# A graph layer with an edge maximum: window positions found without transfers, direct indices for step 0, and the edge weight's share on DVE

## The diff under test

Three parts. The thresholds are compared in four groups ahead of the first scan; PE gets the list's rows at the cuts and counts the edges below each threshold as one row, so no position passes through DRAM. The indices of step 0 are loaded from the inputs into `gi` by two DMAs. The weight is broadcast to all partitions (`wb`), and DVE adds weight times its column of W1 (`w1w`) to `pXdH`, writing `h0`, which the ReLU reads.

```diff
@@ TensorE
             def message_hidden(i, u):
                 step = R * i + u
-                pe.wait_ge(aux_in[u], 32 * (i + 1))
                 pe.wait_ge(xdT_ok, step + 1)
-                nc.tensor.matmul(pXdH[:, :], wc9[:, :], w9[:, u, :], start=True, stop=False)
-                nc.tensor.matmul(pXdH[:, :], w1b[:, :], xdT[:, :], start=False, stop=False)
+                nc.tensor.matmul(pXdH[:, :], w1b[:, :], xdT[:, :], start=True, stop=False)
...
-                if isinstance(i, int) and R * i + u == 1:
-                    cuts()
...
             transpose_edges(0, 0)
+            for g in range(len(CUTS)):
+                cut_tiles(g)
+                if g > 0:
+                    count_edges(g - 1)
+            count_edges(len(CUTS) - 1)
+            def cut_tiles(g):
+                pe.wait_ge(where_ok, g + 1)
+                n = CUTS[g].stop - CUTS[g].start
+                for c in range(CH):
+                    last = nc.tensor.matmul(cut_banks[g][:, 0:n], du[:, c, :], where[:, c, CUTS[g]],
+                                            start=(c == 0), stop=(c == CH - 1))
+                last.then_inc(cut_done, 1)
+            def count_edges(g):
+                pe.wait_ge(below_ok, g + 1)
...
+                for c in range(CH):
+                    nc.tensor.matmul(row, tally[:, 0:1], head[:, c, CUTS[g]], start=(c == 0), stop=False)
+                nc.tensor.matmul(row, tally[:, 1:2], below[:, CUTS[g]], start=False, stop=True).then_inc(tallied, 1)
@@ SyncE
-                sp.dma_start(w9[0:9, u].rearrange("q (t l) -> q t l", l=P),
-                             wpart_d[ds(step * G, G)].rearrange("t c a l -> (c a) t l")).then_inc(aux_in[u], 16)
+                sp.dma_start(wb[:, u], ws_d[ds(step * EB, EB)].rearrange("(a e) -> a e", a=1)
+                             .broadcast_to([P, EB])).then_inc(aux_in[u], 16)
...
-                    sp.dma_start(pos_d.rearrange("(p q) -> p q", q=KQ), at_thr[:, :]).then_inc(pos_out, 16)
-                    sp.wait_ge(pos_out, 16)
-                    sp.dma_start(pos[0:1, :], pos_d.rearrange("(a k) -> a k", a=1)).then_inc(pos_in, 16)
@@ ScalarE
+            for k, a in ((0, src), (1, dst)):
+                act.dma_start(gi[:, 0, k, :], a[0:EB].rearrange("(g p) -> p g", p=P),
+                              allow_slow_non_contiguous=True).then_inc(gi_in, 16)
...
-                act.wait_ge(e_h1, R * i + u + 1)
-                nc.scalar.activation(h1[:, :], pXdH[:, :], ACT.Relu, bias=b1c[:, :]).then_inc(h1_ok, 1)
+                act.wait_ge(h0_ok, R * i + u + 1)
+                nc.scalar.activation(h1[:, :], h0[:, :], ACT.Relu, bias=b1c[:, :]).then_inc(h1_ok, 1)
@@ VectorE
+                def compare(g):
+                    ks = CUTS[g]
+                    for c in range(CH):
+                        link(nc.vector.tensor_scalar(head[:, c, ks], thr_i[:, ks], du[:, c, 0:1], None, ALU.is_gt))
+                        last = nc.vector.scalar_tensor_tensor(out=where[:, c, ks], in0=thr_i[:, ks],
+                                                              scalar=nextf[:, c:c + 1], in1=head[:, c, ks],
+                                                              op0=ALU.is_le, op1=ALU.mult)
+                    last.then_inc(where_ok, 1)
+                def lower(g):
+                    dve.wait_ge(cut_done, g + 1)
+                    ks = CUTS[g]
+                    nc.vector.tensor_tensor(below[:, ks], cut_banks[g][:, 0:ks.stop - ks.start], thr_i[:, ks],
+                                            ALU.is_lt).then_inc(below_ok, 1)
...
+            def weigh(i, u):
+                step = R * i + u
+                dve.wait_ge(aux_in[u], 32 * (i + 1))
+                dve.wait_ge(e_h1, step + 1)
+                if reused(i) or step > 0:
+                    dve.wait_ge(h1_ok, step)
+                nc.vector.scalar_tensor_tensor(out=h0[:, :], in0=wb[:, u, :], scalar=w1w[:, 0:1], in1=pXdH[:, :],
+                                               op0=ALU.mult, op1=ALU.add).then_inc(h0_ok, 1)
...
-                if isinstance(i, int) and R * i + u < 3:
-                    (locate, positions, windows)[u]()
...
                     normalise(*node, 0)
                     residual(*node, 1)
+                if real(*edge_next):
+                    weigh(*edge_next)
                 if real(*node_next):
                     match(*node_next, 1)
...
+            locate()
+            dve.wait_ge(weights_in, 16 * NW)
+            weigh(0, 0)
             run(dve, iteration)
```

More of the change, by code:

```diff
@@ L42, in build @@
     SEEN = 2 * EB
+    CUTS = tuple(slice(k, min(k + 2 * P, KN)) for k in range(0, KN, 2 * P))
     with ExitStack() as ctx:
@@ L51, in build @@
         mask_d = nc.dram_tensor("mask_d", (EP + 1,), bf16).ap()
-        wpart_d = nc.dram_tensor("wpart_d", (CH * P, 3, 3, P), bf16).ap()
-        part_d = nc.dram_tensor("part_d", (3, 2, D), bf16).ap()
+        ws_d = nc.dram_tensor("ws_d", (EP,), f32).ap()
+        part_d = nc.dram_tensor("part_d", (3, D), bf16).ap()
         src_d, dst_d = (nc.dram_tensor(n, (E, 1), i32).ap() for n in ("src_d", "dst_d"))
@@ L56, in build @@
         agu_d = nc.dram_tensor("agu_d", (ROWS, PITCH), f32).ap()
-        pos_d = nc.dram_tensor("pos_d", (KN,), f32).ap()
         w1a, w1b, w2 = sb("w1a", [P, D]), sb("w1b", [P, D]), sb("w2", [P, D])
@@ L64, in build @@
         ident = sb("ident", [P, P])
-        row2 = sb("row2", [1, 2, D])
-        part2 = sb("part2", [1, 3, 2, D], bf16)
-        wc9 = sb("wc9", [P, D], bf16)
+        row2 = sb("row2", [1, D])
+        part2 = sb("part2", [1, 3, D], bf16)
+        w1w = sb("w1w", [P, 1])
         c23 = sb("c23", [P, G * D], bf16)
@@ L77, in build @@
         maskr = sb("maskr", [P, CH, P], bf16)
-        wp = sb("wp", [P, CH, 3, P], bf16)
         ends_t = sb("ends_t", [P, 2, CH * P], i32)
         ld_t = sb("ld_t", [P, CH * P])
-        thr_i = sb("thr_i", [P, KQ, P], i32)
-        thr = sb("thr", [P, KQ * P])
-        thrc_i, thrc, at_thr = sb("thrc_i", [P, KQ], i32), sb("thrc", [P, KQ]), sb("at_thr", [P, KQ])
+        thr_i = sb("thr_i", [P, KN], i32)
+        shift = sb("shift", [P, KN - (KQ - 1) * P])
         base_i, base_f = sb("base_i", [P, STEPS], i32), sb("base_f", [P, STEPS])
         node_i, node_f = sb("node_i", [P, J, P], i32), sb("node_f", [P, J, P])
-        du = sb("du", [P, CH, P + 1])
-        end_i = sb("end_i", [P, CH], i32)
+        du = sb("du", [P, CH, P])
         nextf = sb("nextf", [P, CH])
-        below = sb("below", [P, P])
-        bound_i, bound = sb("bound_i", [1, STEPS + 15, J], i32), sb("bound", [1, KN])
+        head = sb("head", [P, CH, KN], bf16)
+        below = sb("below", [P, KN], bf16)
+        tally = sb("tally", [P, 2], bf16)
+        bound_i = sb("bound_i", [1, STEPS + 15, J], i32)
         pos = sb("pos", [1, KN])
-        win = sb("win", [1, KN])
+        gap = sb("gap", [1, KN])
         win_i = sb("win_i", [1, KN], i32)
@@ L126, in build @@
         mk = sb("mk", [P, R, EB], bf16)
-        w9 = sb("w9", [P, R, EB], bf16)
+        wb = sb("wb", [P, R, EB])
         agu = sb("agu", [P, R, G, D + 4])
-        xsT, xdT, h1 = (sb(n, [P, EB]) for n in ("xsT", "xdT", "h1"))
+        xsT, xdT, h0, h1 = (sb(n, [P, EB]) for n in ("xsT", "xdT", "h0", "h1"))
         agg = sb("agg", [P, 2, EB])
@@ L154, in build @@
         pZn = [bank("pZn0"), bank("pZn1")]
+        cut_banks = pZn + [pHn, pXn]
         padded = sem("padded")
@@ L180, in build @@
         win_in = [[sem(f"win_in{k}_{h}") for h in range(2)] for k in range(R)]
+        gi_in = sem("gi_in")
         gi_ok = sem("gi_ok")
@@ L189, in build @@
         xsT_ok, xdT_ok = sem("xsT_ok"), sem("xdT_ok")
-        h1_ok = sem("h1_ok")
+        h0_ok, h1_ok = sem("h0_ok"), sem("h1_ok")
         agg_ok = sem("agg_ok")
@@ L217, in build @@
         cut_done = sem("cut_done")
-        pos_ok = sem("pos_ok")
-        pos_out = sem("pos_out")
-        pos_in = sem("pos_in")
+        below_ok = sem("below_ok")
+        tallied = sem("tallied")
         win_ok = sem("win_ok")
@@ L228, in build @@
         late_out = sem("late_out")
-        NW = 9
+        NW = 10
         def at(i, u, d):
@@ L275, in load_edges, with first_indices @@
                 load_list(wrow[:, :, :].bitcast(i32), weight, E, weight_done)
+            def first_indices(src, dst, done):
+                for k, a in ((0, src), (1, dst)):
+                    sp.dma_start(gi[:, 0, k, :], a[0:EB].rearrange("(g p) -> p g", p=P),
+                                 allow_slow_non_contiguous=True).then_inc(done, 16)
             sp.wait_ge(padded, 1)
             load_edges(src, dst, edge_weight.bitcast(i32), dst_in, src_in, edge_weight_in)
-            sp.dma_start(row2[0:1, 0, :], W1[2 * D:2 * D + 1, :]).then_inc(rows_in, 16)
-            sp.dma_start(row2[0:1, 1, :], c2.rearrange("(a d) -> a d", a=1)).then_inc(rows_in, 16)
+            sp.dma_start(row2[0:1, :], c2.rearrange("(a d) -> a d", a=1)).then_inc(rows_in, 16)
```

(129 more changed lines are left out.)

## The program it belongs to

```python
msg_in = concatenate([h[src], h[dst], w[:, None]], axis=1)      # 257 columns
msg = relu(msg_in @ W1 + b1) @ W2 + b2
agg = segment_max(msg, dst, num_segments=n)
agg = where((deg > 0)[:, None], agg, 0)
upd = relu(concatenate([h, agg], axis=1) @ U1 + c1) @ U2 + c2
x = layernorm(x + upd)
```

## Where the time went without the edit

| what | value |
|---|---|
| time, median of 3 | 1180.98 us |
| the profiled execution: its time, its span | 1181.45 us, 1179.6 us |
| busy: PE, DVE, ScalarE, GpSimd | 1106.2, 944.7, 585.8, 775.8 us |
| chain that ended last: PE, DVE | 91%, 3% |
| 600 to 900 us: PE, DVE busy | 298.58, 252.47 us of 300 |
| 600 to 900 us: share of DMA engines busy, rate | 0.79, 224 GB/s |
| 15 to 30 us: PE, DVE busy | 5.39, 3.65 us of 15 |
| residual add on DVE, 128x512 from PSUM, mean of one | 688 ns |
| ReLU of the edges on ScalarE, 128x512, mean of one | 687 ns |

### One profiled run, no edit

The page is one execution under the profiler, slowest core; times in us unless marked ns, Lnnn a source line. Parts: engine busy times, 40 slices in busy tenths (PEclk is TensorE's granted clock), DMA queues, the critical chain, the costliest instruction groups (busy, mean ns, idle before and its releaser), DMA issues.

```text
span 1179.6 us, 27771 instructions
## 1 busy us (share of the span) xinstructions
PE 1106.2 (94%) x6733; PEld 854.8 (72%) x6832; DVE 944.7 (80%) x3311; ACT 585.8 (50%) x1276; POOL 775.8 (66%) x799
## 2 busy tenths in 40 slices
PE   2579999999999999999999999999999999999972
PEld 1457777777777777777777777777777777777762
DVE  3468888888888888888888888888888888888884
ACT  1145555555555555555555555555555555555531
POOL 6777777777776676776777776766766767764000
PEclk9899999999999999999999999999999999999997
DMA  5158787878877877777878778778778787787551
GB/s 167 47 149 220 230 225 231 235 220 232 240 214 228 238 208 231 225 219 234 219 219 237 219 222 236 213 226 233 224 220 233 214 232 221 222 234 211 167 166 57
DMA packets 266765, 248.36 MB, mean 211 GB/s; under 512 B 37163, under 2 KB 204102, under 8 KB 266735
## 3 DMA queue, kind: packets, MB, share of 16 engines
q1 hardware_dynamic: 187789, 169.39, 49.7%
q0 software_dynamic: 25088, 51.43, 15.9%
q10 hardware_dynamic: 53858, 27.21, 8.0%
HBM read 169.50 MB, written 78.41 MB: 210 GB/s over the span
## 4 chain that ended last, share of the span: by engine, by line
PE 91%; DVE 3%; DMA 1%; issue 1%; ACT 1%; SPq 1%; POOL 0%; ACTq 0%; DVEq 0%
PE pZn L631 16%; PE pHn L618 14%; PE pHn L615 14%; PE pAU L608 7%; PE pM L599 7%; PE pXdH L593 7%; PE pXdH L595 7%; PE pXn L585 7%; PE pXs L576 4%; PE pXdH L576 4%; PE pXdH L592 2%; PE pZn L629 2%; PE pZn L568 1%; DMA agw<-agu_d 1%; DMA agu_d<-agu 0%
## 5 line engine op out<-in xcount | busy, mean ns | idle before, releaser
L438 POOL DMA_INDIRECT xs<-in_x_dram,gi x392 | 376.8, 961 | 182.5 <-issue 111.6
L438 POOL DMA_INDIRECT xd<-in_x_dram,gi x392 | 391.9, 1000 | 119.6 <-issue 118.0
L618 PEld LDWEIGHTS pHn<-lm,agw 128*128 128x128 f32 x1568 | 206.8, 192 | 94.1 <-issue 94.1
L975 DVE TENSOR_SCALAR on<-on,mv,rstd 128x128 f32<-128x128 f32 x784 | 226.7, 366 | 7.1
L719 ACT ACTIVATE hn<-pHn,c1c 128x512 f32<-128x512 f32 x196 | 134.7, 687 | 167.5 <-PE pHn L618 164.1
L631 PE MATMUL pZn<-u,hn 128*128 128x128 f32 x1568 | 206.6, 275 | 8.8 <-ACT hn L719 3.9
L631 PEld LDWEIGHTS pZn<-u,hn 128*128 128x128 f32 x1568 | 206.0, 192 | 7.2
L618 PE MATMUL pHn<-lm,agw 128*128 128x128 f32 x1568 | 207.5, 275 | 0.0
L615 PE MATMUL pHn<-xnT,u1a 128*128 128x512 f32 x392 | 201.3, 595 | 0.0
L956 DVE TENSOR_TENSOR on<-pZn,xn 128x512 f32<-128x512 f32 x196 | 134.8, 688 | 72.1 <-PE pZn L631 70.7
L933 DVE TENSOR_TENSOR_SCAN agg<-mk,agg,pM 128x512 f32<-128x512 bf16 x97 | 124.1, 1280 | 74.1 <-PE pM L599 74.1
(11 more groups left out here) (102 smaller groups left out, 1085.3 us busy)
## 6 DMA issues: line engine op xcount, KB each, us to landing
agw<-agu_d SPq DMA_DIRECT2D x784, 64.5 KB
xn<-in_x_dram SPq DMA_DIRECT2D x98, 512.0 KB, 5.6
out_dram<-on SPq DMA_DIRECT2D x97, 512.0 KB
agu_d<-agu ACTq DMA_DIRECT2D x98, 258.0 KB
mk<-mask_d SPq DMA_DIRECT2D x98, 128.0 KB
xs<-in_x_dram,gi POOLq DMA_INDIRECT x392
xd<-in_x_dram,gi POOLq DMA_INDIRECT x392
w<-wpart_d SPq DMA_DIRECT2D x98, 9.0 KB
```

What stands on the lines that cost most here:

```text
L438: pool.indirect_dma_start(rows[:, u, j, :], None, x[:, :], bass.IndirectOffsetOnAxis(ap=gi[:, u, k, j:j + 1], axis=0)).then_inc(gathered[u ...
L618: last = nc.tensor.matmul(pHn[:, :].rearrange("p (g j q) -> p j g q", j=G, q=P // G)[:, j], agw[:, u, b * G + j, 0:D], lm[:, b * G + j, :] ...
L975: last = nc.vector.tensor_scalar(z[:, g, :], z[:, g, :], mv[:, b, g, 0:1], rstd[:, b, g:g + 1], ALU.subtract, ALU.mult)
```

## Measured

The kernel now needs 1.5% less time.

The changed kernel takes 1162.08 us, the median of 4 runs (1161.64 to 1163.21), against 1180.55 us (4 runs, 1180.01 to 1181.06) for the kernel before in the same comparison: a ratio of 0.9845, 95% interval 0.9828 to 0.9862. It is 18.5 us faster. The profiled execution has a span of 1161.5 us, against 1179.6.

A forecast was written before the change was run, and what follows sets the result against it. TensorE (PE) was taken to bound the kernel away from its ends. From 1181 us, 15 us off in the full steps and 12 us at the start gave 1154 us, range 1141 to 1172 us in 8 cases of 10.

The forecast's parts named there:

- The full steps: Roughly 94 steps: removing the edge-weight matmul frees 0.21 us of PE each, 20 us in all, of which 15 us stay.
- The 5 us taken off: Expected loss from the 20 us of freed PE time, as the chain before the message matmul only just fits; 15 us stay.
- The feared way to slower: PE waits for DVE's whole pass every step, losing 0.48 us in 94 steps, 45 us; ends at 1214 us; slower 0.08.
- The chain with hardly any room: Per step, aggregates, DVE's weight pass and ReLU end at 603.4 us, before PE's message matmul at 603.55; 0.1 to 0.2 spare.
- DVE stays under PE's time: Per step, DVE's busy 9.36 us, about 0.4 us of gaps and the new pass make 10.5 us, under PE's 10.93.
- The start: Before the second step's w1b matmul: threshold work moves into DVE's idle time, that matmul comes 13 us earlier; 12 us gained.
- I count nothing: Broadcast weights add 256 KB per step to DMA engines busy for 0.79 of the time; no cost was counted.
- The price of the pass in the edge-only steps: The extra DVE pass in the edge-only steps near the kernel's beginning takes back about 1 us of the gain there.
- same: Outcome that the whole kernel's time does not change against the kernel before; chance 0.04.

## Review

### Why the prediction came out as it did

**The full steps: right in mechanism; the size was in part a guess.** The prediction said that the removed product holds PE for 0.21 us per step, that PE binds, and that a part of these 20 us would be lost at the messages, so that 15 stay. Measured are 15.1 us: the mean step went from 11.147 to 10.985 us. This is the main cause of the outcome, and it was shown by putting back only the PE time: a product of zeros in the same place brought the step to 11.148 us and the kernel from 1162.08 to 1177.52 us. The 5 us taken off had no sum behind them (a chain that fits with 0.1 to 0.2 us to spare loses nothing), so that they come out this well is partly luck. The feared way to slower, a wait for the whole pass in every step (0.48 us), did not come: the wait is 0.05 us in the mean.

**The chain with hardly any room: right.** The prediction read from the timeline that aggregates, weight pass and ReLU would end 0.1 to 0.2 us before PE wants the messages. In the trace after they end between 0.24 us before and 0.08 us behind (83 steps), and 43 of 93 steps lose something. Putting the edge share (0.89 us, the product of the step before's maximum with its half of U1) ahead of the message product on PE took the step to 10.938 us, so all of the 0.21 us was off. Two durations made the chain a little longer than reckoned: the pass has a median of 726 ns where 688 were taken, and the ReLU takes 722 ns from SBUF where it took 687 from PSUM. For fp32 `tensor_tensor` at 512 elements the Trainium skill, in "VectorE: DVE Perf Modes", section "The TRN2 errata", states 691 ns; the residual add agrees with 689, while the pass, a scalar_tensor_tensor, is longer. The same section of the Trainium skill has ScalarE's fixed cost at 224 cycles from SBUF and 172 from PSUM, which at the 1.2 GHz given there is an estimated difference of 43 ns; the rows here show 35 ns in the same direction.

**DVE stays under PE's time: right.** The prediction put DVE's work at 9.36 us per step (9.38 by the row of 600 to 900 us) and its gaps at 0.4 us, for which it named no row; with the pass that is 10.5 us, under PE's time. DVE went from 252.47 to 272.63 us busy in 300, and with the edge share ahead of the messages the step reached 10.938 us with all of DVE's work in it.

**The start: this step failed.** The prediction gave it 12 us: the second step's w1b product 13 us earlier (from 53.44 to 40.4 us), less 1 us for the pass in the edge-only steps. The first scan, forecast about 4 us later, came 12.4 us later (33.60 to 46.00 us). The product came at 48.51 us, and the first full step at 74.48 us instead of 75.72, which is 1.2 us. The idea behind the term, that work moves into idle time of DVE, holds only where the third part is left out: with the weight's share back on PE the first full step starts at 65.89 us, 9.8 us earlier than before. Three things that the sum had left out or mis-sized took it back; their amounts overlap and do not add up:

- The order on PE. The cuts (the products that pick the list's rows at the thresholds) were queued behind the transposes of step 0, which wait for gathers, so DVE's work did not fit into its idle time: the first cut came back at 31.78 us although the comparisons were ready at 21. With the cuts put first, the first full step starts 7.5 us earlier (1.7 of it by PE's clock, below) and the kernel takes 1156.12 us. The order alone does not account for the loss: with the weight's share back on PE it is the same, the gathers land 3 us earlier, and 9.8 us of gain remain.
- "I count nothing" for the broadcast loads. That held in the full steps; at the start it probably did not. The gathers were issued 3.75 us earlier, but landed 1.6 us later (26.46 against 24.82 us). In the changed kernel 1 MB of broadcast weights for the first four steps, 0.5 MB of masks and 1 MB of node rows are issued between 16 and 22 us, among these gathers; with the weight's share back on PE the masks, the node rows and small weight loads go out from 24.67 us on, and the gathers land at 23.49 us. No run moved these loads alone, so this cause is argued from the traces, and it is open how much of it is the broadcast. The Trainium skill states in "DMA: Bandwidth & Descriptors", section "Issuing engines are not separate DMA queues", that transfers of all issuing engines run on the same 16 DMA engines and interleave; the landing times here fit that.
- The price of the pass in the edge-only steps was put at 1 us. Steps 0 to 3 take 34.3 us in the changed kernel and 28.9 with the weight's share on PE. Each of steps 2 and 3 takes 0.7 us more; the rest lies in the first two, where the pass waits until DVE has finished the window positions and where PE's clock fell (below).

Of the total of 27 us forecast, 18.5 came. The result lies inside the forecast range of 1141 to 1172 us because that range was wide, not because the start was understood. The chances did not fit that range: 1172 us would be only 0.7% under the time before, yet "same" had 0.04. The 1.8 us behind the last w1b product were not forecast; they are there too with the weight's share back on PE (65.5 us against 67.2), so they belong to the other parts. Their cause was not followed.

### What to carry to other kernels

Where one engine is busy all the time, what it is relieved of comes back in full only if the work that replaces it fits ahead of that engine's next wait; a small exchange in the order of its products can be enough room. Work that is moved ahead into idle time has to be moved ahead on every engine of its chain: look at what stands in front of it in each queue, not only in the one that was idle. A load that costs nothing in the steady state may cost at the start, where it lands among the transfers that everything waits for; here that is argued from the landing times and not shown by a run.

### What the runs showed of the hardware that was not expected

TensorE's granted clock fell at the start of the changed kernel, and it had fallen there in the kernel before, too. Windows of 4 us of the changed kernel (stretch, length, busy us and count of PE, PEld, DVE, ACT, POOL, then granted clock, DMA share and GB/s):

```profile
40.00:44.00 4.00, 2.14 (x9) 0.71 (x5) 3.43 (x9) 0.30 (x1) 3.23 (x3) 1.00 0.17 49
44.00:48.00 4.00, 3.20 (x10) 1.95 (x10) 1.22 (x1) 1.17 (x3) 2.94 (x4) 0.64 0.20 53
48.00:52.00 4.00, 3.50 (x4) 1.17 (x4) 0.00 (x0) 1.04 (x3) 3.08 (x4) 0.51 0.51 148
52.00:56.00 4.00, 2.35 (x14) 1.70 (x14) 1.76 (x2) 0.79 (x2) 3.09 (x4) 1.00 0.23 63
```

The same stretch of time with the cuts ahead of the transposes, in one window, and then a window of the kernel before:

```profile
45.00:60.00 15.00, 8.85 (x43) 5.63 (x44) 5.79 (x7) 6.36 (x14) 11.41 (x12) 1.00 0.37 98
```

```profile
30.00:45.00 15.00, 3.90 (x13) 1.26 (x12) 11.09 (x17) 2.58 (x5) 11.95 (x11) 0.79 0.15 45
```

In the changed kernel PE had been idle for 2.34 us ahead of the message product at 44.48 us, while it waited for DVE's first pass and the ReLU. From 48 to 52 us the clock is 0.51, which is the lower of the two levels, 1.2 GHz, and the pairs of w1b and w1a products in that stretch take 2.08 and 1.61 us, against 1.12 and 0.87 for the same pairs at the full clock. With the cuts first PE's waits at the same places are 1.65 to 1.71 us, and the clock stays at 1.00. Step 1 lasts 9.83 us in the changed kernel and 8.14 us with the cuts first, and the two pairs make up that difference: 1.7 of that run's 7.5 us are clock, not order.

The other kernels agree. With the product of zeros PE's idle time ahead of the message product was 2.24 us, with the messages behind the edge share 2.54 us, and in both the clock was 0.57 from 44 to 48 us and 1.00 from 48 us on. With the weight's share back on PE the longest wait from 30 to 60 us was 1.75 us, and the clock stayed at 1.00. In the kernel before PE had been idle for 9.44 us ahead of its cuts at 44.98 us, and the clock was 0.79 from 30 to 45 us and 0.87 from 45 to 60; the first 48 of these products took 7.35 us, where at the pace of the last eight (0.89 us) it would be 5.3, so the clock cost some 2 us, an estimate from these rows. A part of what the first two parts gained at the start is therefore clock.

No run changed an idle time alone, so it is not shown that its length decides. Nor does the granted clock tell everything: PE was idle for 10.81 us ahead of the transposes of step 0 at 26.59 us in the changed kernel, and the window from 24 to 32 us says 1.00, yet a group of four transposes held PE for 0.88 us there and for 0.44 us at 55.68.
